# One integer step for the seed of an inverse root, and low weights behind the unit keys

### Which function is being tuned?

```python
# 1. quaternion memory attention over 2048 tokens, 128 features
keys   = (h @ Wk.T + bk).reshape(B, L, 32, 4)
keys   = keys / max(norm(keys), 1e-12)               # unit keys
values = (h @ Wv.T + bv).reshape(B, L, 32, 4)
memory = cumsum(quat_mul(values, keys), axis=1)
retrieved = quat_mul(memory, quat_conj(keys)) / sqrt(positions)
x = x + ga * (layernorm(retrieved) @ Wo.T + bo + h)
# 2. six layers of windowed attention and a gated feed-forward
for i in range(6):
    q, k, v = split(shift_tokens(x) @ Wqkv[i])       # 16 heads of 64
    q, k = l2norm(q) * qs, l2norm(k) * ks            # then rotated
    x = local_attention(q, k, v) @ Wo[i] + x
    x = ffn(shift_tokens(x)) + x                     # layer norm, gelu gate
```

### Which lines change?

The seed of `rsqrt` is made by one VectorE instruction, an arithmetic shift right by one and an exclusive or with 0x3FFFFFFF, instead of a shift and then a multiply-and-add; the constants of the polynomial steps take up the different scale of that seed. The number of steps falls from nine to eight, and in the loop the slot that held the last two holds one. The column version for the feed-forward's layer norm still uses both integer steps. GpSimd's low weights of layer 0 now stand behind the wait for all four groups of unit keys.

```diff
-THIRD_A = 0.375 ** 0.5
-THIRD_B = -1.25 / THIRD_A
-RSQRT_OPS = 9
+SEED_BITS = 0x3FFFFFFF
+SEED_SCALE = 2.0 ** 62.4375
+THIRD_A = 2.0 ** 100, (0.375 * SEED_SCALE ** 5) ** 0.5 / 2.0 ** 100
+THIRD_B = -1.2515 * SEED_SCALE ** 3 / (0.375 * SEED_SCALE ** 5) ** 0.5
+THIRD_C = 1.8765 * SEED_SCALE
+RSQRT_OPS = 8
...
             tables(0)
+            pool.wait_ge(k_unit, GROUPS)
             for j in range(PARTS):
                 weights_low(0, j)
-
-            pool.wait_ge(k_unit, GROUPS)
             pool.memset(kT[:, :, :, :], 0.0).then_inc(cleared, 1)
...
             def rsqrt(y, s, a, b):
 
-                yield from halved_exponent(y, s, a)
-                yield lambda: v.scalar_tensor_tensor(a, y, THIRD_A, y, ALU.mult, ALU.mult)
-                yield lambda: v.tensor_tensor(a, a, s, ALU.mult)
+                yield lambda: v.tensor_scalar(y.bitcast(I32), s.bitcast(I32), 1, SEED_BITS, ALU.arith_shift_right, ALU.bitwise_xor)
+                yield lambda: v.scalar_tensor_tensor(a, y, THIRD_A[0], y, ALU.mult, ALU.mult)
+                yield lambda: v.scalar_tensor_tensor(a, a, THIRD_A[1], s, ALU.mult, ALU.mult)
                 yield lambda: v.scalar_tensor_tensor(b, a, THIRD_B, a, ALU.add, ALU.mult)
-                yield lambda: v.scalar_tensor_tensor(y, b, 1.875, y, ALU.add, ALU.mult)
+                yield lambda: v.scalar_tensor_tensor(y, b, THIRD_C, y, ALU.add, ALU.mult)
                 yield lambda: v.scalar_tensor_tensor(a, y, -0.5, y, ALU.mult, ALU.mult)
                 yield lambda: v.tensor_tensor(a, a, s, ALU.mult)
                 yield lambda: v.scalar_tensor_tensor(y, a, 1.5, y, ALU.add, ALU.mult)
...
                 if following:
-                    inv_norms(g + 1, (7, 8))
+                    inv_norms(g + 1, (7,))
                 if this:
                     output(g, 1)
```

### What did one profiled run look like?

How to read it: one execution, slowest core, us unless ns; L and a number is a source line. 1 busy time by engine, 2 the same in 40 slices (tenths; PEclk the granted TensorE clock), 3 DMA queues, 4 the chain that set the end, 5 groups by cost and what they waited for, 6 DMA issues and landing times.

```text
span 535.8 us, 12304 instructions; the slowest of 8 cores (532.7 to 535.8 us)
## 1 busy us (share of the span) xinstructions
PE 413.6 (77%) x4595; PEld 338.5 (63%) x4595; DVE 402.0 (75%) x1014; ACT 323.2 (60%) x592; POOL 297.1 (55%) x186
## 2 busy tenths in 40 slices
PE   2643426379889899898898898897988988988784
PEld 2532314258677678677777776785776776777663
DVE  4689854684887977978868868879779788688544
ACT  2540013365685686776876866866867757758540
POOL 3087102556665657676566856676765966465300
PEclk9775755797999999999999999999999999999985
DMA  6910005414244233554244543336431641341300
GB/s 168 275 52 0 1 0 181 134 53 106 77 122 99 76 105 80 160 129 109 81 119 107 172 120 83 117 80 184 135 80 43 164 114 42 80 103 57 80 1 15
DMA packets 24057, 52.28 MB, mean 98 GB/s; under 512 B 2720, under 2 KB 6816, under 8 KB 24000
## 3 DMA queue, kind: packets, MB, share of 16 engines
q1 hardware_dynamic: 24000, 51.51, 36.0%
HBM read 40.69 MB, written 10.81 MB: 96 GB/s over the span
## 4 chain that ended last, share of the span: by engine, by line
DVE 41%; PE 25%; ACT 19%; issue 10%; DMA 2%; POOL 1%; SPq 1%; DVEq 1%; ACTq 0%
PE ps L675 8%; PE ps L747 7%; DVE tr L1044 5%; ACT kT L492 4%; DVE pr L1072 4%; DVE mx L1066 4%; ACT L496 4%; PE ps L648 4%; ACT pr L500 4%; DVE od L1086 2%; ACT sq L471 2%; DVE fg L1142 2%; DVE rn L870 2%; DMA tr<-in_x 2%; PE ps L766 2%
## 5 line engine op out<-in xcount | busy, mean ns | idle before, releaser
L1044 DVE TENSOR_TENSOR tr<-ps,tabl 128x1024 f32<-128x1024 f32 x80 | 95.9, 1219 | 75.9 <-ACT sq L471 75.9
L357 POOL TENSOR_TENSOR u<-tr 128x512 f32<-128x512 f32 x80 | 100.0, 1272 | 61.2 <-DVE tr L1044 61.1
L370 POOL TENSOR_TENSOR u<-u,rn 128x1024 f32<-128x1024 f32 x40 | 75.3, 1903 | 58.4 <-DVE rn L881 58.4
L363 POOL TENSOR_TENSOR sq<-sq 128x1024 f32<-128x1024 f32 x20 | 47.6, 2378 | 58.0 <-ACT sq L471 57.9
L648 PE MATMUL ps<-whi,xs 128*128 128x512 f32 x240 | 78.1, 408 | 0.0
L648 PE MATMUL ps<-wlo,xs 128*128 128x512 f32 x120 | 57.8, 482 | 19.3 <-issue 12.4
L511 ACT ACTIVATE od<-ps 128x512 f32<-128x512 f32 x40 | 23.9, 598 | 80.0 <-PE ps L675 80.0
L492 ACT ACTIVATE kT<-ps 64x512 f32<-64x512 f32 x80 | 47.3, 591 | 15.1 <-PE ps L675 14.1
L648 PEld LDWEIGHTS ps<-whi,xs 128*128 128x128 f32 x240 | 47.4, 197 | 7.0
L471 ACT ACTIVATE sq<-ps 128x512 f32<-128x512 f32 x80 | 45.9, 598 | 9.8 <-PE ps L648 8.1
L731 PE MATMUL ps<-vf,pT 128*32 128x128 f32 x1280 | 43.0, 275 | 10.1 <-ACT pT L505 10.1
(11 more groups left out here) (178 smaller groups left out, 846.0 us busy)
## 6 DMA issues: line engine op xcount, KB each, us to landing
vf<-v_scratch SPq DMA_DIRECT2D x80, 256.0 KB, 5.4
v_scratch<-vs SPq DMA_DIRECT2D x20, 512.0 KB, 2.6
wraw<-in_wqkv SPq DMA_DIRECT2D x18, 512.0 KB, 4.6
wo<-in_wo SPq DMA_DIRECT2D x6, 512.0 KB, 7.0
w<-in_w SPq DMA_DIRECT2D x6, 341.0 KB, 7.6
w<-in_w SPq DMA_DIRECT2D x6, 192.0 KB, 6.9
tr<-in_x SPq DMA_DIRECT2D x3, 256.0 KB, 9.5
scl<-in_scl SPq DMA_DIRECT2D x1, 768.0 KB, 13.0
```

The costliest lines, as they stand in the source:

```text
L357: pool.tensor_tensor(uh[:, j, :, :, lo], th[:, j, :, 0, :, lo], th[:, j, :, 1, :, hi], ALU.add).then_inc(added, 1)
L363: pool.tensor_tensor(sh[:, :, 0, :], sh[:, :, 0, :], sh[:, :, 1, :], ALU.add).then_inc(folded, 1)
L370: pool.tensor_tensor(x, x, rn[:, g % 2, j * H:(j + 1) * H].unsqueeze(2).broadcast_to([P, H, DH]), ALU.mult).then_inc(done, 1)
L1044: v.tensor_tensor(tr[:, c, :, :].rearrange("p s (h d) -> p s h d", d=DH), q, cs, ALU.mult).then_inc(rotated, 1)
```

### What were the times without the change?

| | |
|---|---|
| time, median of 3 | 539.05 us (538.57 to 539.17) |
| the profiled execution | 537.95 us, span 535.8 us on the slowest core (core 7) |
| busy in the span | PE 413.6 us (77%), DVE 402.0 (75%), ACT 323.2 (60%), POOL 297.1 (55%) |
| the chain that ended last, by engine | DVE 41%, PE 25%, ACT 19%, issue 10% |
| of it the second integer step of the seed, line 870 | 2% |
| mean granted TensorE clock | 0.918 on core 7, 0.925 to 0.931 on the others |
| the last of the unit keys, line 968 | starts with two others at 51.98, 1.89 us in all |
| second quaternion product, line 249 on DVE | starts at 61.30 us |
| line 870 in the loop (128x32) | 531 / 540 / 1200 ns least, median, most |

### Faster or slower?

Change in run time: -1.2%.

The kernel after takes 532.36 us (532.06 to 532.61) against 538.81 us before (537.97 to 539.17), all runs taken together: a ratio of 0.9882, 95% interval 0.9865 to 0.9899, or 6.45 us less (5.4 to 7.3). The profiled execution took 532.39 us, its spans 524.0 to 530.5 us. VectorE is busy for 394.9 us instead of 402.0, and has 988 instructions instead of 1014.

A forecast was written before the change was run, and what follows sets the result against it. The prediction saw two bounds: VectorE's key norms held up by GpSimd in the prologue, and the tile's last slot before the second output product. It summed 2.5 + 0.6 + 1.4 = 4.5 us to 534.5 us, between 530.5 and 537.6.

The forecast's parts named there:

- the unit keys: Prologue: three VectorE steps shrink by 2.0 us each and one goes; keys 6.6 us earlier, 47.2 us instead of 53.9.
- what is given back: Prologue: GpSimd's 7.88 us subtraction and 2.44 us clearing stall VectorE's gate steps; the product begins only 2.5 us earlier.
- The two numbers under the forecast for core 7: Prologue: GpSimd ends about 57.5 us; about 1.4 us of gate steps remain, so the product begins near 58.8.
- the small norms: Small norms on the path lose a step of about 0.2 us three times: 0.6 us.
- the vacated slot of the tile: Loop tile: removed step costs 0.54 us, but the step taking its place should wait for GpSimd's sums, near 308.3 us.
- the prediction's way to be slower: Combined integer step 0.2 us longer per tile, stalled gate steps give back the prologue's gain: 543 us; chance of slower 0.05.
- its way to be faster: Loop rival: the step in the vacated place does not wait for GpSimd, 0.35 us a tile, 527.5 us; no separate chance.
- the term of the tile: Loop: second output product starts 0.2 us earlier, but TensorE projects until 312.14 us; 0.07 us for 20 tiles, 1.4 us.
- The sum: Whole kernel: 2.5 + 0.6 + 1.4 = 4.5 us gained, so 534.5 us; chance of faster 0.86.

The follow-up runs named there:

- four kernels with that seed and without a spare step: Kernel after (532.36 us); seed alone (536.57 us); after without layer 0's subtractions (530.97 us); after with the inverse root's last loop step behind the second output product (533.09 us).
- the order alone: Kernel before with only the three subtractions of low weights moved behind all unit keys, old seed kept; 534.79 us, ratio 0.9927.
- the PSUM spare step: Kernel after plus one spare VectorE product on 128x32, one operand in PSUM, ahead of the second output product; 533.36 us in one run.

### Why was the prediction right, and where its sum was off?

**The main cause.** While GpSimd worked, VectorE's steps of the key norms, whose operands all lie in SBUF, ended only when GpSimd's operation had ended. The kernel before subtracted the low weights while VectorE made the inverse roots of the keys, so steps of 0.56 us took 2.58 us. With the subtractions moved behind the unit keys and nothing else changed, the unit keys came 6.07 us sooner (14.12 us behind the biased keys instead of 20.19), the loop began 2.65 us sooner, and the kernel took 534.79 us, ratio 0.9927 (0.9907 to 0.9947) to the kernel before. The new seed alone took 536.57 us, ratio 0.9954 (0.9914 to 0.9994): 0.9 us in the prologue, and 0.22 us in about half of the tiles. Both together: 532.36 us.

**Right: the unit keys.** The prediction had them 6.6 us sooner; against the biased keys they are 6.46 us sooner (20.19 to 13.73).

**Right, a little too small: what is given back.** The prediction said that GpSimd's subtractions and its clearing of kT, now behind the keys, would stall VectorE's gate steps, and that the product with the conjugate keys would begin 2.5 us earlier. Measured behind the biased keys it begins 3.08 us earlier (28.01 to 24.93), and with the subtractions left out it began 3.5 us earlier still. One gate operation took 2.25 us on seven cores and 4.59 on core 7, and 0.29 once GpSimd was done. The two numbers under the forecast for core 7 were off in opposite ways: GpSimd ended at 57.07 us instead of 57.5, and from there to the product it took 1.76 us instead of 1.4. That the product began there at 58.83 us, where 58.8 had been forecast, is in part luck.

**Too small: the small norms.** The prediction counted one removed step of 0.2 us in each of three small norms, 0.6 us. There are four on the path: a layer norm and the first group's keys ahead of the last biased keys, and two layer norms behind the product; the step took 0.17 to 0.23 us in the kernel before. The stretch up to the biased keys lost 0.46 us and the one behind the product 0.41, 0.87 us in all. With the rest the prologue gained 3.93 us where 3.1 were forecast.

**Right: the vacated slot of the tile.** The prediction said that the step that takes the place of the second integer step would wait for GpSimd in its stead. By the groups of VectorE's instructions on core 1, before (busy us, then the mean ns of one, then idle before):

```profile
L870 DVE TENSOR_SCALAR rn<-ra 128x32 int32<-128x32 int32 x20 | 12.1, 603 | 0.1
...
L875 DVE SCALAR_TENSOR_TENSOR ra<-rn 128x32 f32<-128x32 f32 x20 | 3.8, 191 | 0.0
```

and after:

```profile
L877 DVE SCALAR_TENSOR_TENSOR ra<-rn 128x32 f32<-128x32 f32 x20 | 12.2, 612 | 0.1
L876 DVE TENSOR_SCALAR rn<-ss 128x32 int32<-128x32 int32 x20 | 7.4, 372 | 0.0
```

The 0.6 us of the removed instruction did not go away. The floating-point step that took 191 ns before takes 612 ns in its place. The whole step was on the chain that ended last, for 2% of the span, and yet only 0.2 us a tile could be had. The combined integer step, 372 ns, is as long as the single shift was (377 ns on core 1), so the prediction's way to be slower, 0.2 us more for that step in each tile, did not come true; nor did its way to be faster, that the step in the vacated place would not wait.

**Wrong: the term of the tile.** The prediction gave 0.07 us to each of 20 tiles, since TensorE would be in its projection until just before the output product ended. That end is a modelled one. The row to read was the wait: TensorE's weight load of the transposes stood idle for 0.50 us, until the output product. So the slot is worth all of its 0.2 us: with a spare product of 0.19 us put back into it, the ordinary tile went from 20.47 and 20.72 us to 20.67 and 20.92, near the 20.70 and 20.94 of before. Behind that product VectorE is idle for 1.97 us with the spare step and 1.96 without, so the slot counts through TensorE. It was also wrong that all tiles gain. Of the 19 gaps between tiles eleven do. Six begin with a layer's first tile, where TensorE waited for the product only 0.04 to 0.09 us before, so there was nothing to gain; one of these, the ninth, even lost 0.37 us. In two more, the thirteenth and the seventeenth, VectorE shows a new idle stretch (0.22 and 0.26 us, the cause open), and the gain is missing. On a core whose clock was alike in both executions the loop gained 2.0 us where 1.4 were forecast: the price of a tile was too small and the number of tiles too large, and that the two errors partly cancelled was luck.

**The sum.** 3.93 us of the prologue and 2.0 of the loop make 5.9 us, inside the measured 5.4 to 7.3; 4.5 were forecast. The 2.0 are those of one core. On four cores of the profiled execution a fall of TensorE's clock in the ninth gap left 0.3 to 0.4 us of them, and on three others the loop gained 3.5 us or more, since a fall in the first gap, which every core had before, was missing. So what of the loop's gain reaches the slowest core is not settled. The rest up to the median of 6.45 is not assigned either: when the last of x arrives varies by some microseconds from core to core and from run to run (14.5 to 18.5 us).

### What carries over to other kernels?

Before moving work on GpSimd, look for VectorE operations in the same microseconds whose duration is that of GpSimd's operation rather than their own; the gain is what those waits cost on the critical chain, less what the moved work will stall in its new place. An instruction that takes long because it waits for another engine is not worth its duration: remove it, and the next one waits. Price a slot by the wait that the consumer shows behind it, not by the modelled end of another engine's row.

### What did the runs show of the hardware?

Here the place of the operands decided whether a VectorE operation waited. A spare product on 128x32 with both operands in SBUF took 1.92 us beside GpSimd's scaling (0.19 us in the one tile where it met none), and the same with one operand in PSUM 0.19 us beside the same scaling. Reductions did not wait: the row sums, 1.21 us, overlapped GpSimd's additions and kept their length. The Trainium skill, page "SBUF — State Buffer", section "Who interferes with whom", says that a VectorE instruction with two SBUF inputs contends with a GpSimd instruction that reads SBUF, and that a reduction never contends on this chip; the traces agree. The Trainium skill says in the same section that single-input operations can contend in a mode of two ports; here such an operation on 128x256 took 2.25 us beside the clearing of kT and 0.29 us without it. The traces don't show its mode.

When GpSimd had several operations in a row, VectorE mostly got one step in between two of them. Beside the three subtractions of the kernel before, each step on 128x384 took 2.58 us; at the end of the moved subtractions seven cores got one operation in ahead of the clearing, and core 7 did not, so that one operation took 4.59 us.

TensorE's granted clock falls on some cores of one execution and not on others. In the ninth gap after, core 0 stood at 0.50 of full speed, the lower of the two levels of 1.2 and 2.4 GHz, from 286 to 288 us, and core 1 stayed at 1.00; the gap was 22.88 us against 21.29, so a fall cost 1.6 us. What TensorE did before doesn't tell the two apart: in the 8 us from the start of that tile's exponential it was busy for 6.73 us on core 0 and for 6.71 on core 1. The fall was seen only with the new seed's shorter tiles: of the four kernels with that seed and without a spare step, 15 of 32 profiled cores show it in the ninth gap, and of the kernel before, the one with the order alone and the one with the PSUM spare step none of 24. So the shorter tiles came with that cost on about half of the cores; by what link stays open.

In the same four kernels VectorE shows idle stretches for which the profile has nothing that it waited for, in the ninth, thirteenth, fifteenth and seventeenth gaps, at the same instructions on all cores (0.29, 0.22, 0.21 and 0.26 us after):

```profile
280.71 0.69 DVE L1088 TENSOR_TENSOR od<-ps,ri 128x512 f32<-128x512 f32 x1 [0.29 <-issue]
```

The kernel before, with 26 VectorE instructions more, has none of them; with the PSUM spare step, 20 more than after, there is a single one, in the second gap (0.26 us; the gap is 21.02 us instead of 20.70), and the ninth is 20.94 again. The first of them goes with the 0.37 us that the ninth gap lost. What makes them stays open.
